# Differential attention on one core: the routed norm's four steps and ScalarE's first pack of q and k stand in earlier units

## The diff under test

Four pieces of the routed norm and one piece of the attention itself are hung on other units. Nothing is added and nothing left out: the power goes from unit 6 to 3, the shift from 9 to 5, the scalings from 10 and 11 to 7 and 8, and the first pack of q and k (two copies on ScalarE, half j = 0) from 12 to 11. The second pack stays in 13.

```diff
@@ GpSimd
-                    if norms is not None and u == 6:
+                    if norms is not None and u == 3:
                         pool.wait_ge(n_var_ready, norms + 1)
                         nc.gpsimd.tensor_tensor(n_rstd[:], n_var[:], neghalf[:, 0:TG], ALU.pow).then_inc(n_rstd_ready, 1)
@@ ScalarE
                     if norms is not None:
-                        if u in (10, 11):
-                            normalise(norms, (0, 1) if u == 10 else (2, 3))
+                        if u in (7, 8):
+                            normalise(norms, (0, 1) if u == 7 else (2, 3))
@@ ScalarE
-                        if u in (12, 13):
-                            j = u - 12
+                        if u in (11, 13):
+                            j = (u - 11) // 2
                             a.wait_ge(rot_ready, A * 2 + j + 1)
@@ VectorE
-                if u == 9:
+                if u == 5:
                     dve.wait_ge(n_rstd_ready, g + 1)
                     nc.vector.scalar_tensor_tensor(n_shift[:], n_mv[:, :, 0], -1.0, n_rstd[:], ALU.mult, ALU.mult).then_inc(n_shift_ready, 1)
```

## The computation

```python
x = x + 0.5 * _L0_ffn_ref(_layernorm(x), ...)      # 8 experts, top 2, one shared
x = x + _L0_attn_ref(_layernorm(x), ...)           # the stage of the change
x = x + 0.5 * _L0_ffn_ref(_layernorm(x), ...)      # its norm and routing: "routed norm"
...
# _L0_attn_ref, 16 batches of 256 tokens, 16 heads of 8, two maps per head
q1, q2, k1, k2 = rope of (x @ Wq.T + bq), (x @ Wk.T + bk)
a1 = softmax(causal(q1 @ k1.T / sqrt(8)))
a2 = softmax(causal(q2 @ k2.T / sqrt(8)))
out = (a1 - lam * a2) @ v
out = out * rsqrt(mean(out * out) + EPS) * head_norm_w * 0.8
return out @ Wo.T + bo
```

## Where the time went without the edit

| what | value |
|---|---|
| median of 3 runs | 1381.78 us (1380.03 to 1381.95) |
| the profiled execution, its own time | 1379.17 us |
| its span in the trace | 1377.4 us |
| TensorE / weight loads | 1086.1 us (79%) / 784.3 us (57%) |
| VectorE | 968.5 us (70%) |
| ScalarE | 703.9 us (51%) |
| GpSimd | 845.1 us (61%) |

### One profiled run, no edit

How to read it: one execution, slowest core, us unless ns; L and a number is a source line. 1 busy time by engine, 2 the same in 40 slices (tenths; PEclk the granted TensorE clock), 3 DMA queues, 4 the chain that set the end, 5 groups by cost and what they waited for, 6 DMA issues and landing times. The chain is left out here.

```text
span 1377.4 us, 33048 instructions
## 1 busy us (share of the span) xinstructions
PE 1086.1 (79%) x11600; PEld 784.3 (57%) x11600; DVE 968.5 (70%) x2546; ACT 703.9 (51%) x1327; POOL 845.1 (61%) x984
## 2 busy tenths in 40 slices
PE   3555787656989898988989886587777497999787
PEld 1323656524666666666666664466666274666556
DVE  7546555446888999989998974485554784778662
ACT  4522443334766767777776765234444363444164
POOL 5755455522677778878888878515546232888751
PEclk9767999869999999999999998689989598999989
DMA  8112322122111111111111110332221400000001
GB/s 252 46 36 92 82 76 70 38 86 51 48 40 44 37 37 46 45 45 45 45 49 51 39 33 19 107 87 71 71 61 40 126 1 0 1 1 1 1 18 45
DMA packets 92561, 71.72 MB, mean 52 GB/s; under 512 B 39409, under 2 KB 81809, under 8 KB 91761
## 3 DMA queue, kind: packets, MB, share of 16 engines
q1 hardware_dynamic: 82960, 48.58, 13.4%
q0 software_dynamic: 9440, 21.02, 4.5%
HBM read 30.19 MB, written 24.17 MB: 39 GB/s over the span
## 5 line engine op out<-in xcount | busy, mean ns | idle before, releaser
L1913 ACT ACTIVATE diff_prob<-diff_st_ps 128x512 f32<-128x512 f32 x384 | 225.7, 599 | 132.6 <-PE diff_st_ps L2369 128.1
L2065 DVE TENSOR_REDUCE diff_peak<-diff_s_ps 128x2 f16<-128x512 f32 (+1 forms) x384 | 256.4, 683 | 40.7 <-PE diff_s_ps L2344 20.3
L433 POOL DMA_INDIRECT exp_ys<-moe_y_sb,moe_dest x156 | 157.2, 1008 | 171.1 <-ACT moe_y_sb L516 134.3
L1840 POOL TENSOR_SCALAR_AFFINE_SELECT diff_prob<-diff_prob 128x256 f32<-128x256 f32 (+1 forms) x384 | 183.5, 492 | 101.8 <-ACT diff_prob L1913 99.9
L2369 PE MATMUL diff_st_ps<-diff_qT,diff_k_one 128*128 128x256 f16 (+1 forms) x1024 | 147.5, 248 | 4.7 <-DMA diff_qT<-diff_peakT 4.4
L2392 PE MATMUL diff_ot_ps<-diff_prob,diff_v 128*32 128x128 f32 x3072 | 124.6, 280 | 9.4 <-POOL diff_prob L1840 6.6
L503 ACT ACTIVATE moe_act<-moe_g_ps 128x512 f32<-128x512 f32 x94 | 55.2, 587 | 117.8 <-remote 80.3
L509 ACT ACTIVATE moe_h_hi<-moe_h 128x512 f16<-128x512 f32 x94 | 59.2, 630 | 96.1 <-DVE moe_h L741 79.6
L2344 PE MATMUL diff_s_ps<-diff_k_one,diff_qT 128*128 128x256 f16 x512 | 98.9, 275 | 0.0
L741 DVE TENSOR_TENSOR moe_h<-moe_act,moe_u_ps 128x512 f32<-128x512 f32 x94 | 64.2, 683 | 49.0 <-ACT moe_act L503 20.3
L2392 PEld LDWEIGHTS diff_ot_ps<-diff_prob,diff_v 128*32 128x32 f32 x3072 | 72.8, 109 | 44.6 <-issue 22.9
(11 more groups left out here) (400 smaller groups left out, 3073.4 us busy)
## 6 DMA issues: line engine op xcount, KB each, us to landing
moe_xg<-exp_xs SPq DMA_DIRECT2D x78, 130.0 KB
diff_k_one<-diff_kT SPq DMA_DIRECT2D x128, 64.0 KB, 2.0
diff_qT<-diff_peakT SPq DMA_DIRECT2D x256, 1.0 KB
diff_yg<-exp_ys SPq DMA_DIRECT2D x14, 256.0 KB
fetched_yg<-exp_ys SPq DMA_DIRECT2D x7, 512.0 KB, 3.9
diff_k_tri<-diff_kT SPq DMA_DIRECT2D x64, 50.0 KB
diff_q_tri<-diff_qT SPq DMA_DIRECT2D x64, 50.0 KB
exp_ys<-moe_y_sb,moe_dest POOLq DMA_INDIRECT x156
```

Source lines behind the costliest of these rows:

```text
L433: nc.gpsimd.indirect_dma_start(out=ew.ys, out_offset=bass.IndirectOffsetOnAxis(ap=dest[:, s, j:j + 1], axis=0), in_=y_sb[:, s % YR, j], in ...
L1840: nc.gpsimd.affine_select(out=pr, in_=pr, compare_op=ALU.is_ge, fill=0.0, base=0, pattern=[[0, n], [1, P]], channel_multiplier=-1).then_in ...
L1913: nc.scalar.activation(prob[:, u % RING], st_ps[:, u % 2], ACT.Exp, scale=SCALE).then_inc(exp_ready, 1)
L2065: nc.vector.tensor_reduce(to, s_ps[:, u % 2].rearrange("p (m k) -> p m k", m=n), op=ALU.max, axis=AX.X, negate=True).then_inc(max_ready, 1)
```

## A guess before measuring

No single engine was taken as the attention stage's limit, but the order of VectorE, GpSimd and ScalarE hand-overs inside a turn. +5 us (routed norm) and +1 (pack) gave 1387.5 us, range 1380 to 1392.

## On the chip

Change in run time: +0.68%.

The changed kernel takes 1387.74 us (median of 19 runs, 1381.55 to 1398.17), the kernel before on the same chips 1379.84 us (19 runs). The ratio is 1.0068, 95% interval 1.0048 to 1.0088: slower by 0.7%, about 9 us by the ratio and 7.9 by the medians. The profiled execution of the changed kernel took 1395.04 us, so its trace is of one of the longer runs.

What follows compares the result with a forecast made beforehand.

Steps and rivals of the forecast that it cites:

- The shift in unit 5 waits for the power: VectorE's unit 5, routed norm: VectorE stalls about 1.1 us, in other turns perhaps 0.8, until GpSimd's power ends near 508.8.
- What a stall is worth: Turns with a routed norm: second-half rms power and both rope sums come later, about 0.7 us in each of 7, 5 us.
- The power's new place: GpSimd, unit 3: power starts after two selects, takes 1.0 us; only VectorE's resulting stall priced, no term for the move itself.
- The earlier pack doesn't gain, since the second rope sum stands behind exp 12: ScalarE units 11 and 12: pack delays exp 12, its select and GpSimd's second sum; about +0.1 us in 16 turns, 1 to 2.
- the way to the other side: Attention turns: key pack 0.45 us forward, stall absorbed; 16 turns give 7 us, 1375 us; faster by over 0.2%: 0.18.
- The sum: Whole kernel: +5 us from the routed norm and +1 from the pack, near 1387.5 us.
- little: ScalarE's routed-norm scalings: they filled idle time before, so moving them gives little; no size stated.

## Review

### Why the prediction of a small loss was right, and where its steps missed

The main cause of the loss is the routed norm's part, above all that VectorE's shift, moved early, waits for GpSimd's power: 9.0 us of idle time where there were 0.6. Moved alone, its four pieces made the kernel slower by 0.88% (0.65 to 1.11) and in a second run by 0.76% (0.52 to 1.01); the earlier pack of q and k alone made it slower by 0.33% (0.19 to 0.47). Together they cost 0.68% (0.48 to 0.88), less than the sum, and the intervals don't settle by how much less. Within the norm's part VectorE's stall before the early shift, together with the scalings' move, is the larger share (0.46% beyond the power's own 0.30%, by the middles of two ratios); the rest is the power's new place.

- **The shift in unit 5 waits for the power: right.** The prediction said that VectorE comes to the shift when GpSimd, just out of its 2.9 us power, still owes two selects and the 1.0 us of the routed norm's power, and stands for 0.8 to 1.1 us. Traced: 0.75 to 1.31 us in six turns, near the forecast, and 3.46 us in the last one, which was not foreseen; 9.0 us in all, where it was 0.6 before. With the shift one unit later the idle time was 3.4 us, and the first two turns with a norm took 33.3 us each, against 33.8 and 34.2 with the shift in unit 5; 3.2 of the 3.4 us were in the last turn. The whole program gained 0.27% by it, but the intervals of the two ratios overlap (1.0041, 1.0024 to 1.0058, against 1.0068, 1.0048 to 1.0088), so that size is loose.
- **What a stall is worth: mis-sized.** The prediction gave the norm's part 0.7 us a turn, 5 us in all. Alone it measured 12.2 and 10.5 us by the two ratios. It said that GpSimd's power for the second half's rms norm would come 0.5 to 0.7 us later, and the rope sums with it; in an execution of the norm's part alone it came 0.8 to 1.3 later within its turn, and VectorE's first piece of the key pack 0.6 to 1.2. In this execution, in which GpSimd held no VectorE instruction for more than about 0.5 us, the seven turns were 6.5 us longer, 0.9 each; in another, one was held for 1.74 us and its turn was 1.6 us longer than in the first. So a part of the rest is a cause that the prediction didn't have; how large a part over many executions wasn't measured.
- **The power's new place, priced at nothing by itself: missed.** The prediction priced the stall that the moved power causes and gave no term, and no reason for none, to the move itself. Moving the power alone, with nothing waiting for it, cost 0.30% (0.12 to 0.49). In four turns VectorE's sum of the two maps, with both inputs in SBUF, took 1.5 to 1.8 us, as against 0.3 to 0.4 in the same turns before, and these turns were 1.0 to 1.4 us longer. GpSimd's multiplication and three selects, 1.0 to 1.3 us later in the turn than before, now ran at that moment; that they are the cause is read from the times of the two engines in all four turns, not from a run that keeps them apart. In the changed kernel the same kind of collision hit another piece of VectorE twice (1.73 us, as against 0.22 to 0.54), in turns that were 3.5 us longer. In the execution without long holds the norm's part made the same two turns only about 0.6 us longer; the hold adds 1.6 us to GpSimd's wait for the mean square (2.67, as against 1.09), and the rest isn't explained.
- **The earlier pack doesn't gain, since the second rope sum stands behind exp 12: right, with the size too small.** Forecast 1 to 2 us, 0.1 a turn; measured alone 4.6 (2.6 to 6.5), 0.2 a turn in its trace. ScalarE finished earlier and then stood for 1.04 us until the sum came, which started typically 0.85 us after VectorE's products for it, in place of 0.08. Shown by taking that obstacle away: with the pack early and GpSimd's second sum moved to unit 11 as well, ahead of the select of exp 12, the kernel took 1374.77 us, 0.43% faster than its kernel before (0.25 to 0.62). The prediction had named 1375 us as the way to the other side, if the sum weren't held up by exp 12 and VectorE's stall were absorbed. With the first of these met the time came; but this kernel leaves the norm's part as it was, so the second wasn't tried, and in the change as made neither holds. Moving the second sum alone wasn't run; before the change it started 0.08 to 0.23 us after VectorE's products, so it had next to nothing to gain.
- **The sum: close by luck.** 5 and 1 on 1381.78 make 1387.8, written as 1387.5, and 1387.74 was measured. But the median before in that comparison was 1379.84: the forecast rise was 5.7 us and the measured one 7.9 by medians, 9 by the ratio. Both terms were too small, 5 against 10.5 to 12.2 and 1 against 4.6; that the two parts together cost less than their sum, and that the kernel before was measured lower, brought the number back.

Not separated: the scalings' move from units 10 and 11 to 7 and 8 was never run alone, so "little" for it stays untested. What the whole program does outside of attention varied from trace to trace by several us (the span less 15 of its turns is 898 us before, 901 after, 895 with the norm's part alone and 907 with the pack alone), so single spans don't rank these kernels; the ratios of many runs do.

### What to carry to other kernels

Before a consumer is moved up, add up what its producer's engine still has ahead of the producing piece at that moment; here two selects and the piece itself, 2.2 us behind a long power, and the consumer's engine had no slack. When an engine gets room in front of a long hand-over, ask which piece of another engine is now behind it in program order: the pack in unit 11 lost 0.33% while the sum stood behind exp 12, and gained 0.43% against the kernel before once the sum was moved too. Reordering work on GpSimd is not free even when nothing waits for it: look at which VectorE instructions with two SBUF inputs fall beside it in the new order, and at what waits behind them. A hold of 1.74 us ahead of the mean square, for which GpSimd waits, made its turn 1.6 us longer; one of 1.54 us in unit 10, behind it, 0.2, each seen in a single turn.

### What the runs showed of the hardware that was not expected

A VectorE instruction with two SBUF inputs that meets GpSimd at work may be held for much longer than one GpSimd instruction: 1.81 us in place of 0.29 (128x128), 1.73 in place of 0.22 to 0.54 (128x64), and 2.40 in place of 0.15 to 0.35 for a shift of 4 elements a lane. In all three it ended within 0.15 us of the end of GpSimd's run of instructions without a gap between them (multiplication and three selects, or select, copy, multiplication and three selects), not of the one it met first. It isn't always so. In the changed kernel the shift was twice held for 0.71 us (0.35 in the other turns) and ended with the second instruction that it met, the copy, while GpSimd went on without a gap; and a product of 128x256 took 1.33 us in the kernel before, in place of 0.42, and ended 0.28 us after the one rope sum that it had met, while a select followed without a gap. What decides it, these runs don't show. The Trainium skill, page "SBUF — State Buffer", section "🔬 SBUF: two separate sides", describes the shared port pair as an exclusive lock, held for the whole instruction by whichever started first. The holding agrees with these traces (1.81 us in place of 0.29); that it can go on over several instructions is what they add. Beside GpSimd's power on 4 elements a lane (1.00 us) the same 128x128 sum wasn't held at all, 0.29 us. Whether it is hit depends on a few tenths of a microsecond: the 128x64 product was held in two of seven turns of one execution of the changed kernel and in none of the kernel before, which is also a way for the executions of one kernel to differ, though no run here measured how much of their spread it makes.
